# The token pass of a two-layer graph network on one core: statistics for four tiles at a time, expert weights between output stores, smaller last batches

## Chip, core and metric

The kernel runs on one core of a Trainium2 chip. The metric is device microseconds of one execution. The core has TensorE for matrix products (PE; its weight loads are PEld), VectorE (DVE), ScalarE (ACT), GpSimd (POOL), and SyncE (SP), which here only issues DMAs; 16 DMA engines move the data. Each engine works through its own queue in order and waits for others by semaphores.

## The reference

The reference is a network of two layers over 6250 tokens (nodes) of 256 features and 200000 edges. Layer 0 adds a relational graph convolution and a linear-attention mixer, then a sliced attention; layer 1 adds a graph convolution and a second mixer, then a mixture of eight experts. Only that last block matters here:

```python
xn = _layernorm(x)                                # before it: layer 1's graph step and mixer
x = x + graph1(xn) + mixer1(xn)
tokens = _layernorm(x)
probs = softmax(tokens @ router_w.T)              # 8 experts
rw, re = top_k(probs, 2); rw = rw / max(rw.sum(), 1e-12)
out = tokens
for e in range(8):
    h = gelu(tokens @ w1[e] + b1[e])
    out = out + combine[:, e:e+1] * (h @ w2[e] + b2[e])
x = x + out
```

`combine` holds a token's two weights `rw` at its two experts `re`, and zero elsewhere.

## The kernel before

The tokens lie in 49 tiles of 128 (the last has 106). The work goes in phases, and at each phase's end every engine waits for all. Two long phases gather rows of a table for all edges (POOL issues the gathers), with the dense products beside them. The two phases' parts at issue here are the start of the second gather phase, and the last phase, which has three parts:

**The token pass.** All five engines run loops over `first_tiles()`, which yields steps `u` and, for each, up to five tile numbers: `u`, `u-1` and so on, so that one tile passes through the engines in successive steps. `acc` holds, for each tile, the sum of the layer times the node's degree; `rdeg` is one over the degree. In step `u`:

- VectorE forms three coefficients of tile `ta = u-2` (L1910, L1911, L1912) from the power that POOL made, then the statistics of tile `u` (L1914, L1916) and its scaled variance (L1918). In some steps it also runs a part of `route`.
- POOL raises that variance to the power -0.5 (L951), and issues one waiting scatter (L937).
- ScalarE writes `x + tokens` of tile `ta` into one of the four buffers `c_x34` (L1194), overwrites the tile in `acc` with the normalised token (L1196), copies the transposed tile `tb = u-3` out of PSUM (L1201) and the router's results of tile `tc = u-4` (L1204).
- TensorE multiplies tile `tc` by the router's weights (L2382), then transposes tile `tb` (L1963).
- SP stores `c_x34` of each tile into `out` (L828). Before the first store it has issued the loads of all expert weights, `w1` and `w2`, 2 MB each (L816, L817), the biases (L818, L819), and 14 stores that zero spare tiles of the table by expert (L824).

`BATCH` splits the tiles into batches. Behind a batch's router results, `route(b_, part)` chooses the two experts of each token in four parts on VectorE, one part a step: the first expert (L1850 to L1860), the second (L1863 to L1868), the weights (L1872 to L1874, behind an exponential on ScalarE, L1209), and the rows in the table (L1879 to L1881, behind the rank matmuls L2369 to L2373 on TensorE). Then POOL scatters the batch's tiles to the table `xn_4_by_expert`, one DMA for each tile and choice. The last batch is routed behind the loop; `tables()` then computes which tile of the table belongs to which expert (to L1903).

**The experts.** SP zeroes the rows behind each expert's last token (L833) and loads 112 table tiles in turn (L848); TensorE, ScalarE and VectorE compute the expert, and POOL adds the result to `out` (L963). Between the adds of the first 41 tiles POOL issues the scatters of the second choice.

The order within an engine is the order of the code. A buffer is reused when its reader has signalled: before L1194 ScalarE waits, from the fifth tile on, for the store that last read the same buffer:

```python
if due(ta - 3):
    act.wait_ge(*upto(f"s_out{ta % 4}", 16 * (ta // 4)))
```

## Time and profile before

| | us |
|---|---|
| median of 3 runs | 5498.62 (5491.9 to 5499.14) |
| the profiled execution | 5486.26 |
| its span | 5484.5 |
| PE busy in the span | 4069.0 (74%) |
| POOL busy | 3415.4 (62%) |
| DVE busy | 2568.0 (47%) |
| ACT busy | 1610.6 (29%) |
| token pass, first operation to the experts' first transposes | 5042 to 5190 |

Engine times are sums of instruction durations; a busy share is a mean over stages with different limits, so what a change in one stage is worth is read from the waits of that stage. Times of rows are microseconds from the span's start unless they say ns.

### The profile page before, as it was taken

The page shows a single profiled execution, that of the slowest core. Times are in us where ns is not written, and L with a number is a line of the kernel's source. Part 1 is how long each engine was busy: PE and PEld are TensorE (multiplying, and loading weights), DVE is VectorE, ACT ScalarE, POOL GpSimd, SP SyncE. Part 2 cuts the span into 40 slices and gives each one's busy share as a digit, 9 for nine tenths or more (in the row PEclk, how much of TensorE's full clock was granted, in tenths as well). Part 3 has the DMA queues.
Part 4 walks back from the last instruction along what each step waited for, and adds up shares of the span by engine and source line. Part 5 has one row for each costly group of instructions (what it writes and reads, how often), then busy time and mean ns, then how long its engine had stood idle before and what let it go on. Part 6 is the DMA issues. An engine that isn't in the chain of part 4 may idle for free.

```text
span 5484.5 us, 95070 instructions
## 1 busy us (share of the span) xinstructions
PE 4069.0 (74%) x18582; PEld 2913.6 (53%) x18583; DVE 2568.0 (47%) x8279; ACT 1610.6 (29%) x3841; POOL 3415.4 (62%) x3613
## 2 busy tenths in 40 slices
PE   4999777777777777776899767677766666665678
PEld 2555455556655555554556544455554444443557
DVE  6888655555555556665784322222211111112635
ACT  0222111111210000000223344455544444444534
POOL 0111477777777777777101477777777777775687
PEclk8999899998999889998999899989988888887599
DMA  2333455545455555554224433333333333334466
GB/s 79 133 126 126 130 139 143 140 140 142 143 146 160 160 159 160 161 156 128 84 73 135 132 113 113 112 112 113 112 113 112 113 113 113 114 108 133 128 121 105
DMA packets 398863, 691.25 MB, mean 126 GB/s; under 512 B 96400, under 2 KB 275392, under 8 KB 391796
## 3 DMA queue, kind: packets, MB, share of 16 engines
q0 software_dynamic: 171360, 435.98, 28.9%
q10 hardware_dynamic: 135244, 125.67, 7.9%
q1 hardware_dynamic: 92168, 128.55, 7.4%
q8 instruction: 37, 0.61, 0.0%
q14 instruction: 54, 0.44, 0.0%
HBM read 559.36 MB, written 130.78 MB: 126 GB/s over the span
## 4 chain that ended last, share of the span: by engine, by line
POOL 46%; issue 24%; PE 20%; DMA 5%; DVE 2%; SPq 1%; POOLq 1%; ACT 1%; ACTq 0%; DVEq 0%
POOL arena L693 45%; PE bank L2047 6%; DMA arena<-y_table,arena 3%; PE bank L2225 2%; PE bank L2275 2%; PE bank L2216 2%; PE bank L2030 1%; PE bank L1963 1%; PE bank L2414 1%; DMA out_x<-arena 1%; PE bank L2062 1%; PE bank L2382 1%; PE bank L2423 1%; PE bank L2287 1%; POOL out_x L963 1%
## 5 line engine op out<-in xcount | busy, mean ns | idle before, releaser
L2081 PE MATMUL bank<-arena 128*128 x7040 | 2046.0, 443 | 1076.8 <-SPq L518 843.4
L2081 PEld LDWEIGHTS bank<-arena 128*128 128x128 f32 x7040 | 1479.5, 219 | 1518.6 <-issue 1299.0
L693 POOL DMA_INDIRECT arena<-y_table,arena x1564 | 1492.6, 954 | 485.9 <-issue 462.5
L693 POOL DMA_INDIRECT arena<-z_table,arena x1564 | 1478.8, 946 | 492.3 <-issue 473.0
L1467 DVE TENSOR_TENSOR acc<-acc,bank 128x256 f32 x880 | 367.9, 418 | 1231.7 <-PE bank L2081 1215.2
L1149 ACT ACTIVATE arena<-iota,dl_t 128x128 f32<-128x128 f32 x1768 | 558.6, 387 | 263.1 <-PE bank L2343 260.8
L1511 DVE TENSOR_SCALAR arena<-iota,dl_t,arena 128x128 f32<-128x128 f32 x1764 | 501.0, 363 | 61.0 <-DVE arena L1506 32.9
L1153 ACT ACTIVATE arena<-arena,ones 128x512 f32<-128x512 f32 x442 | 318.9, 722 | 320.2 <-PE bank L2081 282.7
L895 POOL TENSOR_TENSOR arena<-arena,mhalf 128x1 f32<-128x1 f32 x49 | 50.1, 1023 | 510.7 <-DVE arena L1387 510.7
L2047 PE MATMUL bank<-arena 128*128 128x512 f32 x784 | 356.1, 608 | 7.8 <-issue 7.6
L1482 DVE TENSOR_SCALAR arena<-arena,node_at 128x512 bf16<-128x512 uint16 x443 | 163.9, 370 | 303.3 <-DMA arena<-dst_rows 292.7
L1391 DVE TENSOR_TENSOR arena<-iota,dl_t 128x512 bf16<-128x512 f32 x441 | 302.6, 686 | 6.3
L2047 PEld LDWEIGHTS bank<-arena 128*128 128x128 f32 x784 | 147.5, 193 | 178.3 <-issue 178.3
L1001 ACT ACTIVATE arena<-bank 128x512 f32<-128x512 f32 x196 | 117.3, 598 | 368.8 <-PE bank L2047 368.8
L1391 DVE TENSOR_TENSOR arena<-iota,typ_t 128x32 bf16<-128x32 f32 x884 | 175.5, 199 | 106.0 <-issue 98.2
L963 POOL DMA_INDIRECT out_x<-arena x112 | 174.9, 1561 | 62.0 <-issue 42.3
L2090 PEld LDWEIGHTS bank<-rc,arena 128*128 128x128 bf16 x1768 | 110.6, 102 | 166.1 <-issue 117.6
L1497 DVE TENSOR_TENSOR arena<-arena,bank 128x96 f32<-128x96 bf16 x441 | 109.2, 248 | 183.4 <-PE bank L2090 123.2
L1069 ACT ACTIVATE arena<-bank 128x256 f32<-128x256 f32 x49 | 18.9, 385 | 546.5 <-PE bank L2156 546.5
L1963 PE MATMUL bank<-ident,arena 128*128 128x128 f32 x616 | 124.4, 284 | 65.4 <-DMA arena<-xn_by_expert 51.1
L916 POOL TENSOR_TENSOR arena<-arena,mhalf 128x1 f32<-128x1 f32 x49 | 26.9, 549 | 222.0 <-DVE arena L1387 222.0
L2090 PE MATMUL bank<-rc,arena 128*128 x1768 | 115.5, 177 | 66.6 <-DVE arena L1497 50.2
(397 smaller groups left out, 5069.7 us busy)
## 6 DMA issues: line engine op xcount, KB each, us to landing
arena<-dst_rows ACTq DMA_DIRECT2D x444, 128.0 KB
y_table<-arena SPq DMA_DIRECT2D x49, 1024.0 KB
arena<-xn_t ACTq DMA_DIRECT2D x196, 128.0 KB
arena<-y_table,arena POOLq DMA_INDIRECT x1564
arena<-z_table,arena POOLq DMA_INDIRECT x1564
arena<-xn_by_expert SPq DMA_DIRECT2D x112, 129.5 KB, 2.5
xn_t<-arena ACTq DMA_DIRECT2D x98, 128.0 KB, 3.8
slice_weights_t<-arena ACTq DMA_DIRECT2D x49, 256.0 KB, 2.0
```

The lines of the kernel that those rows point to most:

```text
L693: pool.indirect_dma_start(out=ring[:, at_:at_ + C], out_offset=None, in_=table, in_offset=bass.IndirectOffsetOnAxis(ap=idx_s[:, k:k + 1], ...
L963: pool.indirect_dma_start(out=out[:, :], out_offset=bass.IndirectOffsetOnAxis(ap=s_x[h].bitcast(I32)[:, C:C + 1], axis=0), in_=s_y[h % 4], ...
L1149: act.activation(sq[:, j, :], iota[:, :], ACT.Square, scale=-1.0, bias=span(dl_t, g * GRP + j, 1)).then_inc(sem("g1_sq"), 1)
L1153: act.activation(oh[h], sq, ACT.Relu, scale=-1.0, bias=ones[:, 0:1]).then_inc(sem("g1_oh"), 1)
L1391: return dve.tensor_tensor(v, iota[:, 0:wide].unsqueeze(1).broadcast_to([P, GRP, wide]), span(values, g * GRP, GRP).unsqueeze(2).broadcast ...
L1467: dve.tensor_tensor(at(acc, w), at(acc, w), bank[h % 2][:, 0:C], ALU.add).then_inc(sem(pre + "_add"), 1)
L1482: dve.tensor_scalar(oht[h], drow[h], col(node_at, g), None, ALU.is_equal).then_inc(sem("g0_oh"), 1)
L1511: dve.tensor_scalar(woh[b_][:, j, :], iota[:, :], span(dl_t, g * GRP + j, 1), wgt[b_][:, j:j + 1], ALU.is_equal, ALU.mult).then_inc(sem("g ...
L1963: last = pe.transpose(dst_[:, P * k:P * k + P], src_[:, P * k:P * k + P], ident[:, :])
L2047: last = mm(bank[b_][:, :], xnt[s_][:, P * k:P * k + P], w_all[:, k, 512 * b_:512 * b_ + 512], start=k == 0, stop=k == KC - 1)
L2081: last = mm(bank[h % 2][:, 0:C], lhs[:, j, :], rows_, start=j == 0, stop=j == GRP - 1)
L2090: last = mm(bank[7][:, 3 * R * j:3 * R * (j + 1)], oht[h][:, P * j:P * j + P], at(rc3, w), start=True, stop=True)
```

## The change

1. **Groups of four.** `QUAD = (2, 3, 4, 4, ...)` groups the tiles. VectorE forms variances and POOL powers for a whole group (`c_veps`, `c_rstd`), and VectorE two coefficient rows (`c_shift`, `c_both`) instead of three columns per tile. The variance is no longer scaled by `rdeg` squared: `c_eps` is EPS times the degree squared. `SCALE_AT[t]` is the step in which tile `t` is scaled: 3, 4, 6, 7, 8, 10, 11, 12, and from there `t + 5`. A group's coefficients are due one step after the step behind its last tile's statistics: steps 3, 6, 10, 14, and so on to 50.
2. **The router's results** are copied from PSUM by VectorE, in the step of the router matmuls, instead of by ScalarE.
3. **Weights.** `w1` and `w2` are loaded one expert at a time, 256 KB each: `w1[e]` behind the store of tile `5e + 2`, `w2[e]` behind that of tile `5e + 4`.
4. **Buffers.** `c_x34` has eight buffers, and a store has 8 semaphores for 4.
5. **Batches** are (8, 8, 8, 7, 6, 5, 4, 3) for (8, 8, 8, 8, 8, 6, 3). The first part of `route` of a batch comes three steps after its last tile is scaled (`route_at`): steps 15, 23, 31, 38, 44, 49, 53.
6. **Constants** of the routing are computed on VectorE at the start of the second gather phase, ahead of its wait for the key and value weights.

```diff
-BATCH = (8, 8, 8, 8, 8, 6, 3)
+BATCH = (8, 8, 8, 7, 6, 5, 4, 3)
...
+QUAD = (2, 3) + (4,) * 11
...
+SCALE_AT = []
+for t_ in range(NT):
+    SCALE_AT.append(max([QFIRST[QUAD_OF[t_]] + QUAD[QUAD_OF[t_]] + 1] + [u_ + 1 for u_ in SCALE_AT[-1:]]))
+STEPS = SCALE_AT[-1] + 8
...
-            for u in range(NT + 12):
-                yield [u - k if 0 <= u - k < NT else None for k in range(5)], u
+            for u in range(STEPS):
+                scaled = [SCALE_AT.index(u - k) if u - k in SCALE_AT else None for k in range(3)]
+                yield u if u < NT else None, scaled, u
+
+        def route_at(b_):
+
+            return SCALE_AT[BFIRST[b_] + BATCH[b_] - 1] + 3
...
-            sp.dma_start(w1_sb, w1.rearrange("e (k p) n -> p e k n", p=P)).then_inc(sem("w_moe_in"), 16)
-            sp.dma_start(w2_sb, w2.rearrange("e (k p) n -> p e k n", p=P)).then_inc(sem("w_moe_in"), 16)
...
-                sp.dma_start(out[t * P:t * P + r, :], c_x34[t % 4][0:r, :]).then_inc(sem(f"s_out{t % 4}"), 16)
+                sp.dma_start(out[t * P:t * P + r, :], c_x34[t % 8][0:r, :]).then_inc(sem(f"s_out{t % 8}"), 16)
+                if t % 5 == 2 and t // 5 < NE:
+                    sp.dma_start(w1_sb[:, t // 5, :, :], w1[t // 5, :, :].rearrange("(k p) n -> p k n", p=P)).then_inc(sem("w_moe_in"), 16)
+                if t % 5 == 4 and t // 5 < NE:
+                    sp.dma_start(w2_sb[:, t // 5, :, :], w2[t // 5, :, :].rearrange("(k p) n -> p k n", p=P)).then_inc(sem("w_moe_in"), 16)
...
-                if t is not None:
-                    pool.wait_ge(*upto("c_var", t + 1))
-                    pool.tensor_tensor(c_rstd[:, t:t + 1], c_veps[:, t:t + 1], mhalf[:, 0:1], ALU.pow).then_inc(sem("c_rstd"), 1)
+                if t is not None and t == QFIRST[QUAD_OF[t]] + QUAD[QUAD_OF[t]] - 1:
...
+                    pool.wait_ge(*upto("c_var", q + 1))
+                    pool.tensor_tensor(c_rstd[:, sl], c_veps[:, sl], mhalf[:, 0:QUAD[q]], ALU.pow).then_inc(sem("c_rstd"), 1)
...
-                    act.wait_ge(*upto("c_small", 3 * (ta + 1)))
-                    if due(ta - 3):
-                        act.wait_ge(*upto(f"s_out{ta % 4}", 16 * (ta // 4)))
+                    act.wait_ge(*upto("c_small", 2 * (QUAD_OF[ta] + 1)))
+                    if due(ta - 7):
+                        act.wait_ge(*upto(f"s_out{ta % 8}", 16 * (ta // 8)))
...
-                if tc is not None:
-                    act.wait_ge(*upto("c_r_mm", tc + 1))
-                    act.activation(logits[:, tc, :], bank[6 + tc % 2][:, 0:8], ACT.Copy).then_inc(sem("c_r"), 1)
...
-                if ta is not None:
-                    dve.wait_ge(*upto("c_rstd", ta + 1))
...
+                for q in range(NQ):
+                    if u == QFIRST[q] + QUAD[q] + 1:
+                        sl = slice(QFIRST[q], QFIRST[q] + QUAD[q])
+                        dve.wait_ge(*upto("c_rstd", q + 1))
+                        dve.scalar_tensor_tensor(c_shift[:, sl], c_mv[:, sl, 0], -1.0, c_rstd[:, sl], ALU.mult, ALU.mult).then_inc(sem("c_small"), 1)
+                        dve.tensor_tensor(c_both[:, sl], c_rstd[:, sl], rdeg[:, sl], ALU.add).then_inc(sem("c_small"), 1)
...
+                if tc is not None:
+                    dve.wait_ge(*upto("c_r_mm", tc + 1))
+                    dve.tensor_copy(logits[:, tc, :], bank[6 + tc % 2][:, 0:8]).then_inc(sem("c_r"), 1)
+                for b_ in range(NBT - 1):
+                    if 0 <= u - route_at(b_) < 4:
+                        route(b_, u - route_at(b_))
```

On SP, at the start of the token pass, this is the order before (`in_w` are the expert weights, `in_b` the biases, `xn_by_expert` the table):

```order
L816 DMA arena<-in_w 128x16x256
L817 DMA arena<-in_w 128x16x256
L818 DMA arena<-in_b 128x16
L819 DMA arena<-in_b 128x2048
L824 DMA xn_by_expert<-arena 128x259 x14
L828 DMA out_x<-arena 128x256 x48
```

and this after:

```order
L832 DMA arena<-in_b 128x16
L833 DMA arena<-in_b 128x2048
L838 DMA xn_by_expert<-arena 128x259 x14
L842 DMA out_x<-arena 128x256 x3
L844 DMA arena<-in_w 128x2x256
L842 DMA out_x<-arena 128x256 x2
L846 DMA arena<-in_w 128x2x256
```

The weight loads, first in the row, now stand in pieces behind the third and the fifth store of each five.

On VectorE, in the middle of the pass, behind part 1 of `route`, this is the order before, for one step and the next coefficients:

```order
L1914 BN_STATS arena<-acc 128x6
L1916 BN_AGGR arena<-arena 128x2
L1918 TENSOR_SCALAR arena<-arena 128x1
L1872 TENSOR_SCALAR arena<-arena 128x8
L1873 RECIPROCAL acc<-arena 128x8
L1874 TENSOR_TENSOR acc<-arena,acc 128x8
L1910 TENSOR_TENSOR arena<-arena,rdeg 128x1
L1911 TENSOR_SCALAR arena<-arena 128x1
L1912 TENSOR_SCALAR arena<-arena,rdeg 128x1
```

and this after (L1936 is the copy of the router's results, L1920 and L1921 are a group's coefficients):

```order
L1924 BN_STATS arena<-acc 128x6
L1926 BN_AGGR arena<-arena 128x2
L1936 COPY arena<-bank 128x8
L1881 TENSOR_SCALAR arena<-arena 128x8
L1882 RECIPROCAL acc<-arena 128x8
L1883 TENSOR_TENSOR acc<-arena,acc 128x8
L1920 SCALAR_TENSOR_TENSOR arena<-arena 128x4
L1921 TENSOR_TENSOR arena<-arena,rdeg 128x4
```

The copy, which waits for TensorE's matmuls of the step, now stands ahead of the routing and of the coefficients of the next four tiles.

## Rows read from the trace of the kernel before

**Rows 1.** Stretches: length; PE, PEld, DVE, ACT, POOL busy; clock; DMA share; GB/s.

```profile
5058.00:5069.00 11.00, 0.00 (x0) 0.00 (x0) 3.96 (x21) 0.19 (x1) 2.19 (x4) 0.50 1.00 217
...
5110.00:5140.00 30.00, 24.32 (x110) 18.40 (x110) 25.12 (x123) 22.71 (x60) 23.65 (x30) 0.50 0.38 132
```

**Rows 2.** SP's issues by line, ns min/median/max; landing of L824's, then of L833's.

```profile
L818 SPq DMA_DIRECT2D arena<-in_b x1: 5793/5793/5793, 5044.6 to 5044.6; - x1
...
L824 SPq DMA_DIRECT2D xn_by_expert<-arena x14: 430/432/1042, 5051.0 to 5057.8; - x14
...
DMA to landing us min/median/max: 8.7/9.9/10.8
...
DMA to landing us min/median/max: 2.5/3.9/7.2
```

**Rows 3.** Timeline of ScalarE and TensorE: start, length, operation, idle before and its releaser.

```profile
5048.17 0.60 ACT L1194 ACTIVATE arena<-acc,arena 128x256 f32<-128x256 f32 x1 [0.68 <-DVE arena L1912]
...
5068.81 0.60 ACT L1194 ACTIVATE arena<-acc,arena 128x256 f32<-128x256 f32 x1 [17.05 <-DMA out_x<-arena]
...
5051.74 1.02 PE L2382 MATMUL bank<-arena 128*128 128x8 f32 x4 [0.47 <-ACT arena L1201]
...
5070.36 1.02 PE L2382 MATMUL bank<-arena 128*128 128x8 f32 x4 [17.08 <-ACT arena L1201]
```

**Rows 4.** The chain that ended last: start, length, what.

```profile
5058.48 10.24 DMA out_x<-arena
...
5152.69 1.02 PE bank L2382 x4
...
5156.99 1.02 PE bank L2382 x4
5158.01 0.53 PE bank L1963 x2
5158.57 0.39 ACT arena L1201
5159.00 1.02 PE bank L2382 x4
```

**Rows 5.** Timeline of VectorE around the four parts of one batch's routing.

```profile
5146.70 0.22 DVE L1850 TENSOR_REDUCE arena<-arena 128x8 f32<-128x64 f32 x1 [0.17 <-ACT arena L1204]
...
5148.39 0.15 DVE L1910 TENSOR_TENSOR arena<-arena,rdeg 128x1 f32<-128x1 f32 x1
...
5149.62 0.21 DVE L1863 TENSOR_TENSOR arena<-arena 128x64 f32<-128x64 f32 x1
...
5151.16 0.15 DVE L1910 TENSOR_TENSOR arena<-arena,rdeg 128x1 f32<-128x1 f32 x1
...
5152.84 0.17 DVE L1872 TENSOR_SCALAR arena<-arena 128x8 f32<-128x8 f32 x1 [0.36 <-ACT arena L1209]
...
5153.57 0.16 DVE L1910 TENSOR_TENSOR arena<-arena,rdeg 128x1 f32<-128x1 f32 x1
...
5155.18 0.29 DVE L1879 TENSOR_TENSOR arena<-bank,arena 128x128 f32<-128x128 f32 x1 [0.28 <-PE bank L2373]
```

**Rows 6.** Groups by line in the pass: busy us, mean ns, idle before.

```profile
L1914 DVE BATCH_NORM_STATS2 arena<-acc 128x6 f32<-128x256 f32 x49 | 20.5, 418 | 0.0
...
L1916 DVE BATCH_NORM_AGGREGATE arena<-arena 128x2 f32<-128x6 f32 x49 | 8.9, 182 | 1.7
```

**Rows 7.** Timeline of the pass's end on ScalarE, SP and POOL.

```profile
5164.09 0.18 ACT L1204 ACTIVATE arena<-bank 128x8 f32<-128x8 f32 x1 [1.04 <-PE bank L2382]
...
5175.97 4.08 SPq L833 DMA_DIRECT2D xn_by_expert<-arena  x8
...
5188.14 0.96 POOL L937 DMA_INDIRECT xn_by_expert<-acc,arena  x1 [0.30 <-issue]
...
5198.52 1.62 POOL L963 DMA_INDIRECT out_x<-arena  x1 [9.42 <-DVE arena L1937]
```

**Rows 8.** Timeline of VectorE at the start of the second gather phase.

```profile
3073.09 1.22 DVE L1716 TENSOR_REDUCE arena<-arena 128x16 f32<-128x1024 f32 x1 [10.98 <-DMA arena<-in_mix_wkv_t]
```

More of the change, by code:

```diff
@@ L60 @@
 BMAX = max(BATCH)
+QUAD = (2, 3) + (4,) * 11
+NQ = len(QUAD)
+QFIRST = tuple(sum(QUAD[:q]) for q in range(NQ))
+QUAD_OF = tuple(q for q in range(NQ) for _ in range(QUAD[q]))
+SCALE_AT = []
+for t_ in range(NT):
+    SCALE_AT.append(max([QFIRST[QUAD_OF[t_]] + QUAD[QUAD_OF[t_]] + 1] + [u_ + 1 for u_ in SCALE_AT[-1:]]))
+STEPS = SCALE_AT[-1] + 8
 CAPT = NT + 1
@@ L143, in build @@
             take_turns(lane, then_, 0)
-        for j in range(4):
-            take_turns(f"load_{j}" if j < 2 else f"store_c_{j - 2}", f"s_out{j}", 0)
+        for j, lane in enumerate(("load_0", "load_1", "store_c_0", "store_c_1")):
+            take_turns(lane, f"s_out{j}", 0)
         for step_ in ("g0", "g1"):
@@ L433, in build @@
         d_t1 = ar.take(4 * C).rearrange("p (j n) -> p j n", j=4)
+        desc8 = ar.take(8)
+        base16 = ar.take(16)
+        base3 = ar.take(16, BF16, 3)
+        base_f = ar.take(16, FP32, 3)
+        base_p = ar.take(16, BF16, 3)
+        upto8 = ar.take(64).rearrange("p (e j) -> p e j", j=8)
+        own_row = ar.take(2)
+        c_eps = ar.take(NT)
         kv_at = ar.at
@@ L466, in build @@
         c_rstd = ar.take(NT)
[L467 removed]
+        c_shift = ar.take(NT)
+        c_both = ar.take(NT)
         posf = ar.take(BMAX * 2).rearrange("p (t k) -> p t k", k=2)
@@ L487, in build @@
         ar = Arena(after_c)
-        c_x34 = [ar.take(C) for _ in range(4)]
         c_x4t = [ar.take(C) for _ in range(2)]
@@ L501, in build @@
         s_x = [ar.take(XW) for _ in range(SPB)]
+        c_x34 = [ar.take(C) for _ in range(8)]
+        ar = Arena(s_at)
         s_t = [ar.take(C) for _ in range(4)]
         s_y = [ar.take(C) for _ in range(4)]
+        assert ar.at <= after_norm0, ar.at
         ar = Arena(0)
@@ L969, in _ @@
                 scatter(t, 1)
-            for j in range(4):
-                pool.wait_ge(*upto(f"s_out{j}", 16 * len(range(j, NT, 4))))
+            for j in range(8):
+                pool.wait_ge(*upto(f"s_out{j}", 16 * len(range(j, NT, 8))))
             for q in range(NSH):
@@ L1712, in _ @@
                 return
+            row8 = iota[:, 0:8]
+            chain(dve.tensor_tensor(c_eps, degm[:, :], degm[:, :], ALU.mult))
+            chain(dve.tensor_scalar(c_eps, c_eps, EPS, None, ALU.mult))
+            chain(dve.tensor_scalar(tri_b[:, :], iota[:, :], pcol[:, 0:1], None, ALU.is_gt))
+            chain(dve.tensor_scalar(desc8, row8, -1.0, 8.0, ALU.mult, ALU.add))
+            for k in range(2):
+                chain(dve.tensor_scalar(base16[:, 8 * k:8 * k + 8], row8, float(CAPT * P), float(k * RH * P), ALU.mult, ALU.add))
+                chain(dve.tensor_scalar(own_row[:, k:k + 1], pcol[:, :], float(k * RH), None, ALU.add))
+            chain(dve.tensor_copy(base_f, base16[0:3, :]))
+            chain(split3(base3, base_f, base_p))
+            chain(dve.tensor_tensor(upto8, row8.unsqueeze(1).broadcast_to([P, 8, 8]), row8.unsqueeze(2).broadcast_to([P, 8, 8]), ALU.is_le))
+            chain(dve.memset(tile_exp[:, 0:2], 0))
             dve.wait_ge(*upto("w_kv_in", 16))
@@ L1916, in _ @@
                     dve.bn_aggr(c_mv[:, t, :], c_stats[t % 2]).then_inc(sem("c_ag"), 1)
-                    dve.wait_ge(*upto("c_ag", t + 1))
-                    dve.tensor_scalar(c_veps[:, t:t + 1], c_mv[:, t, 1:2], rdeg2[:, t:t + 1], EPS, ALU.mult, ALU.add).then_inc(sem("c_var"), 1)
-                if t in (3, 5):
-                    route_tables((t - 3) // 2)
-                for b_ in range(NBT):
-                    part = u - (BFIRST[b_] + BATCH[b_] + 5)
-                    if b_ < NBT - 1 and 0 <= part < 4:
-                        route(b_, part)
+                    if t == QFIRST[q] + QUAD[q] - 1:
+                        sl = slice(QFIRST[q], t + 1)
+                        dve.wait_ge(*upto("c_ag", t + 1))
+                        dve.tensor_tensor(c_veps[:, sl], c_mv[:, sl, 1], c_eps[:, sl], ALU.add).then_inc(sem("c_var"), 1)
+                if u == 2:
+                    chain(dve.memset(seen[:, 0, :], 0.0))
+                    chain(dve.memset(pick[:, NT - 1, :, :], 0.0))
+                if tc is not None:
[4 more added lines that the diff above has]
+                        route(b_, u - route_at(b_))
             route(NBT - 1, 0)
@@ L2374, in ranks @@
                 last.then_inc(sem("r_rank_mm"), 1)
-            for (_, _, _, tb, tc), u in first_tiles():
+            for _, (_, tb, tc), u in first_tiles():
                 if tc is not None:
```

60 lines of the change are left out of this document (16 added, 44 removed).

## The prediction

> **What bounds the kernel now.** I read the busy times by stretch [rows 1], then SP's issues of the last token pass [rows 2] (the loops over `first_tiles`, from 5042 us until the experts begin at 5190 us), its timelines [rows 3, 5] and its part of the chain [rows 4]. The pass takes 148 of 5484.5 us, and the change edits little outside it. Three things are to be seen.
>
> First, ScalarE's fifth tile waits 17.05 us for a store of `out` [rows 3]. `c_x34` has four buffers, so tile 4 needs tile 0's store landed. That store is issued only at 5058.48 and lands 10.24 us later [rows 4]: SP first issues both 2 MB weight loads, the biases and 14 zero stores, and DMA is full until then (a busy share of 1.00 and 217 GB/s from 5058 to 5069 [rows 1]).
>
> Second, after it the pass runs on a ring of two engines. A tile costs 1.02 (router matmuls L2382) + 0.53 (transposes L1963) + 0.39 (ScalarE's copy L1201) + 0.07 of handing over = 2.01 us, from 5156.99 to 5159.00 [rows 4]. ScalarE has some 0.4 us of room in it: a copy ends at 5158.96, two scalings of 0.60 [rows 3] near 5160.2, the next transposes near 5160.6 [rows 4]. VectorE is outside the ring and runs ahead of it. TensorE's granted clock is 0.50 there, so 1.2 GHz, although TensorE is busy 24.32 us in 30 [rows 1].
>
> Third, nothing after the pass can take a gain away: POOL, whose scatters and adds set the beat of the first experts, waits 9.42 us for the first expert result [rows 7], and the rest moves with that.
>
> **The change part by part.** The profiled execution took 5486.26 us, 1.76 around a span of 5484.5; the median of the runs shown is 5498.62, that is 12.36 more. The change touches a stretch whose waits have fixed causes, so I take microseconds of the trace off the median.
>
> *Weights between stores, eight buffers: -16.6 us.* In the ring, the matmuls of tile 3 start 18.62 us after tile 2's (5051.74 to 5070.36 [rows 3]) where 2.01 is ordinary: 16.6 lost. Now b1, b2 and the zero stores stand ahead of the first store: 1.0 + 14 x 0.13 = 2.9 MB. At the 217 GB/s of rows 1 that is 13 us. Issuing takes 0.43 (as L824's) to 5.79 (its own, behind full queues) for b1, 0.43 for b2 and 14 x 0.47 with the gaps [rows 2], so 7.4 to 12.8. Store 0 can thus land between 5052 and 5058, with 2.5 us after the last issue [rows 2]. Tile 8 needs it, at about 5061.4 (below). No wait is left, with 3 us to spare at the worst end. The 16 loads of 256 KB take SP about 0.43 each between stores that come every 2.01 us, and they pass nothing but stores; the last goes behind store 39, nine tiles before the end. In bytes, two loads per five tiles add 0.52 MB in 10 us, 52 GB/s on top of 132 [rows 1]: less than the 217 that DMA carried when full.
>
> A rule of the Trainium skill speaks against this (DMA: Bandwidth & Descriptors, section Bandwidth: batch DMAs to 1 MiB or more; its section Anatomy of one DMA puts about 2.0 us on each and then its bytes at 436 GB/s). An estimate by it is 2.6 us for a 256 KB load. What the rows show of that is rival 5.
>
> *Groups of four: start-up +1.9 us.* The list `SCALE_AT` has holes: no tile is scaled in steps 5 and 9, and VectorE must copy a tile's router result before it forms the next group's coefficients. By hand: tiles 0 and 1 scale from 5045.0 and 5046.2; ScalarE is free for tile 0's copy at 5047.4, its matmuls end at 5048.8, VectorE copies (0.2, below) and forms two small results (L1910, of one column, takes 0.15 [rows 5]; two with up to four columns, one behind the other, 0.34), and tile 2 scales at 5049.7 against 5048.17 now [rows 3]. The same happens once more before tile 5 (5056.5). From there tile 7 scales at 5059.4 and tile 8 at 5061.4. Now, without the wait, tile 4 would stand near 5051.65 and tile 7 at 5057.7. Hence +1.7, taken as 1.9; between 1 and 3.
>
> *Fewer VectorE and POOL operations: 0.* Four small operations per tile (the shortest 0.15 us [rows 5]) become three per group, and POOL's 49 powers become 13. Neither engine is in the ring, so this buys only cover for the next item. Were VectorE the bound, it would be worth about 0.7 us a tile.
>
> *Router copy moved to VectorE: +2.5 us.* This is the risk. VectorE now follows the ring step by step, and the parts of `route` stand in it. They hold it for 1.69, 1.54 and 0.73 us (from L1850, L1863 and L1872 to the L1910 behind each [rows 5]); part 3, three operations too, I take as 0.73. A plain step is 0.42 + 0.18 for statistics [rows 6] and the copy, between 0.15 (L1910 [rows 5]) and 0.29 (a read of PSUM sixteen times as large, L1879 [rows 5]), taken as 0.2. Let M be the end of a step's router matmuls. Part 0 ends at M + 1.9, part 1 at M + 4.3, part 2 at M + 5.8, part 3 at M + 7.3, while the ring's matmuls of the next steps end at M + 2.0, 4.0 and 6.0. When a group's coefficients are due behind part 2 (batches 1 and 2, steps 26 and 34), they are ready at 5.8 + 0.34 + 0.1 = 6.2, or 2.2 us behind that step's matmuls; ScalarE would have begun at 1.0 and can absorb 0.4. So 0.8 us is lost. Behind part 1 (batch 4, step 46) it is 1.3, behind part 0 (batch 5, step 50) 1.0, behind part 3 (batch 3, step 42) 0.3; in batch 0 the table load, which costs the ring about 1 us there already, covers it. Together 4.2. Four of these overlap the 0.27 us by which a batch's rank matmuls delay the ring anyway (two beats of 4.30 from 5152.69 to 5156.99, where 4.02 is ordinary [rows 4]), and the last batches' parts work on fewer elements. I take 2.5, between 0 and 4.2. Behind the new wait stand VectorE's statistics and routing; ScalarE and, a step later, TensorE wait for them.
>
> *One batch more, the last ones smaller: +0.3.* Eight rank blocks for seven: 0.27. The end of the pass stays as it was: from the last router result at 5164.09 VectorE finishes the second-last batch, routes a last one of 3 tiles as now, and builds the tables, until SP issues the zero stores at 5175.97 [rows 7]. POOL now issues scatters back to back until 5189.1 [rows 7], 1.27 us each. With 13 powers for 49 and one scatter per 2.01 us step, the 49th goes out near 5163 and the last near 5174; neither holds the experts, due near 5175. If POOL's queue stayed as it is, 2 to 3 us of the gain would be gone.
>
> *Zero stores at the end: -0.4.* The last of eight lands up to 7.2 us after its issue, beside scatters [rows 2, 7]. About three scatters fewer run beside them: 0.4 MB, at 217 GB/s 1.8 us; between 0 and -1.8, taken near 0, as the stores themselves are 1 MB.
>
> *Constants moved before the gather: 0.* About 3 us of small VectorE operations now run while VectorE waits 10.98 us for a weight load [rows 8]. Without that cover they would delay the first gather body by as much.
>
> Sum: -16.6 + 1.9 + 2.5 + 0.3 - 0.4 = **-12.3**. 5498.6 - 12.3 = **5486.3**. With all ends: -16.6 + 1 + 0 + 0.3 - 1.8 = -17.1 and -16.6 + 3 + 4.2 + 0.3 = -9.1, so 5481.5 to 5489.5.
>
> **The rivals.** *1, the lag is larger.* If the groups come 1 to 1.5 us later than by hand (the read of PSUM, the handing over), six batches lose 6 to 9 us on top of 4.2: 5493 to 5498. For it: a step with part 0 holds VectorE for 2.5 us where the ring gives 2.01. Against: it has about four plain steps a batch to recover. *2, the wait stays.* If store 0 lands after 5061.4, every microsecond comes back; the first zero stores land 8.7 to 10.8 us after issue now [rows 2], and one of 10.8 at the latest issue gives 4 us: 5490. Against: 4 MB less ahead of it. *3, slower: VectorE enters the ring for good.* A tile's matmuls wait for the copy two tiles back, about 2.0 us of slack; once VectorE's lag passes that, `route` goes into the ring whole: 4.7 us x 7 batches = 33, with -16.6 + 1.9 + 0.3 - 0.4 gives +18: 5517. By hand the copy in part 2's step comes 1.0 late, half of the slack. *4, the clock rises.* At 2.4 GHz ScalarE's 0.60 + 0.60 + 0.39 [rows 3, 4] bounds a tile at some 1.65 us: 41 tiles x 0.36 = 15 less, 5471. Against: the same matmuls ran at 0.50 for the pass. *5, SP's queue overlaps nothing.* At the shortest landing read for such a store, 2.5 us [rows 2], 65 transfers take 162 us against 98 for the ring: 64 more, 5550. Against: eight stores of 0.13 MB issued within 4.08 us, the last landing at most 7.2 later [rows 2, 7], 1.4 us each.
>
> By the page's rule that queue would take 16 x 2.6 + 49 x 2.3 = 154 us, an estimate on the same side; the eight stores do not agree with it as a rate for a stream.
>
> **How the numbers follow.** Forecast 0.62, rival 1 0.22, rival 2 0.06, rival 3 0.04, rival 4 0.04, rival 5 0.02. A measurement of this kernel can tell about 0.2%, 11.0 us, from no change, so below 5487.6 is faster. The forecast lies close to that line; 0.53 of its 0.62 I put beyond it. Faster: 0.53 + 0.04 = 0.57. Same: 0.09 + 0.22 + 0.06 = 0.37. Slower: 0.06. The range takes in the bounds and the nearer half of rivals 1 and 2: 5480 to 5495.
>
> **What would show it.** Right: no wait of ScalarE's `c_x34` scaling for `out`; first store landed before 5061; a beat of 2.01 us with extra time only where a group follows a part of `route`, 0 to 1.5 us each; holes near the third and sixth tile; zero stores about 12 us earlier; a granted clock of 0.50. Wrong: ScalarE waiting for coefficients in every group, a second wait on a store, POOL still scattering when the first expert result stands, or a second half that does not move with the first.

## The result and the profile after

| | before | after |
|---|---|---|
| median | 5498.65 us (5491.9 to 5501.09, 16 runs) | 5483.73 us (5476.78 to 5487.3, 16 runs) |
| ratio | 1 | 0.9973 [0.9965, 0.9981] |

The change saves 14.9 us; 12.3 were forecast. The two profiled spans, 5484.5 and 5481.8 us, do not show it: in the profiled execution of the changed kernel the pass begins 11.06 us later. Over the profiled executions of all kernels below its start lies between 5042.03 and 5052.42 us where the small constants were not moved, and between 5042.43 and 5053.09 where they were, so this spread is not the change's. So every time below is counted from SP's first issue of the token pass (5042.03 before, 5053.09 after).

SP's part of the timeline after: start, length, engine, line, what, times merged.

```profile
5053.09 0.37 SPq L832 DMA_DIRECT2D arena<-in_b  x1
...
5053.98 7.87 SPq L838 DMA_DIRECT2D xn_by_expert<-arena  x14
5061.89 1.47 SPq L842 DMA_DIRECT2D out_x<-arena  x3
5063.41 0.45 SPq L844 DMA_DIRECT2D arena<-in_w  x1
```

The first store of `out` is issued 8.80 us into the pass (16.45 before: 5058.48 [rows 4] less 5042.03), behind the two biases and the 14 zero stores. The view of the two lines that issue stores and expert weights (ns min/median/max, first and last start; then us from issue to landing):

```profile
L842 SPq DMA_DIRECT2D out_x<-arena x49: 311/332/607, 5061.9 to 5155.3; - x49
...
DMA to landing us min/median/max: 1.7/2.4/5.4
```

```profile
L844 SPq DMA_DIRECT2D arena<-in_w x8: 435/437/456, 5063.4 to 5132.8; - x8
...
DMA to landing us min/median/max: 2.7/3.0/7.5
```

The longest landing, 5.4 us, is that of the sixth store; for the first five the trace has none. What it does show is that ScalarE waits for no store in the whole pass, though tile 8 comes for store 0's buffer at 18.32 (5071.41): the 17.05 us of [rows 3] are gone. The stretch of the ring has the busy times PE, PEld, DVE, ACT, POOL, then clock, DMA share and GB/s:

```profile
5090.00:5120.00 30.00, 23.83 (x108) 17.95 (x107) 18.93 (x92) 21.84 (x47) 17.55 (x19) 0.50 0.57 178
```

Against the second of [rows 1] VectorE is busy 18.9 of 30 us where it was 25.1, and POOL 17.6 where it was 23.7; the router matmuls keep their 2.01 to 2.02 us a tile, at the same clock of 0.50 (1.2 GHz). The end of the pass, by POOL and SP:

```profile
5170.41 1.58 POOL L955 DMA_INDIRECT xn_by_expert<-acc,arena  x1 [0.31 <-issue]
...
5171.55 5.63 SPq L851 DMA_DIRECT2D xn_by_expert<-arena  x8
5184.31 4.07 SPq L866 DMA_DIRECT2D arena<-xn_by_expert  x8
...
5195.13 1.62 POOL L983 DMA_INDIRECT out_x<-arena  x1 [12.96 <-DVE arena L1952]
```

The first is the 49th scatter. The zero stores begin 15.48 us earlier than before, the first add 14.45 us earlier (142.04 for 156.49 [rows 7]), the span's end 13.8. The gain is made before the zero stores, and the experts move with it.

### The profile page after: what moved, and what is told of

Read it like the earlier page. It is cut to its first block, busy times and chain, and to the rows that moved or that the text cites. A ratio compares the mean times of both kernels' runs of the same rounds, so it can differ in the third digit from the quotient of the medians.

```text
span 5481.8 us, 94912 instructions
## 1 busy us (share of the span) xinstructions
PE 4097.7 (75%) x18584; PEld 2930.7 (53%) x18585; DVE 2554.4 (47%) x8190; ACT 1607.4 (29%) x3793; POOL 3409.6 (62%) x3577
## 4 chain that ended last, share of the span: by engine, by line
POOL 45%; issue 24%; PE 20%; DMA 6%; DVE 2%; SPq 1%; ACT 1%; POOLq 1%; ACTq 0%; DVEq 0%
POOL arena L709 45%; PE bank L2062 6%; DMA arena<-y_table,arena 3%; PE bank L2240 2%; PE bank L2290 2%; PE bank L2231 2%; PE bank L2045 1%; PE bank L1978 1%; DMA out_x<-arena 1%; PE bank L2429 1%; PE bank L2077 1%; PE bank L2397 1%; PE bank L2302 1%; PE bank L2438 1%; POOL out_x L983 0%
## 5 line engine op out<-in xcount | busy, mean ns | idle before, releaser
L1021 ACT ACTIVATE arena<-bank 128x512 f32<-128x512 f32 x196 | 117.3, 598 | 367.5 <-PE bank L2062 367.5
L1089 ACT ACTIVATE arena<-bank 128x256 f32<-128x256 f32 x49 | 18.9, 385 | 552.7 <-PE bank L2171 527.6
```

## The experiments

The theory: the gain is the wait behind the weights on SP's queue; the other edits come to about nothing, because the pass runs on the ring of router matmuls, transposes and ScalarE's copy. Its rival: fewer operations on VectorE and POOL, a lighter ScalarE, or earlier scatters carry a good part. A beat is the time from the start of one tile's router matmuls to that of the next tile's. The marks of all kernels, in us after SP's first issue of the pass, are starts in the timeline less that of SP's first row (in e7, e8 and e11 one row holds the eight router matmuls of the last two tiles; the mark is the start of the fifth):

| kernel | last router matmuls | zero stores | first expert load | first add | ratio to before |
|---|---|---|---|---|---|
| before | 121.00 | 133.94 | 145.75 | 156.49 | 1 |
| after | 105.77 | 118.46 | 131.22 | 142.04 | 0.9973 [0.9965, 0.9981] |
| e1_loads | 110.14 | 122.95 | 132.88 | 143.72 | 0.9980 [0.9971, 0.9989] |
| e2_buffers | 111.81 | 124.64 | 135.14 | 145.89 | 0.9986 [0.9977, 0.9995] |
| e3_head | 112.54 | 125.18 | 138.08 | 148.73 | 0.9987 [0.9978, 0.9996] |
| e4_single | 107.67 | 120.39 | 130.46 | 141.47 | 0.9976 [0.9967, 0.9985] |
| e5_batches | 105.28 | 118.08 | 129.26 | 140.18 | 0.9974 [0.9963, 0.9984] |
| e6_actcopy | 105.29 | 117.76 | 130.21 | 140.91 | 0.9974 [0.9964, 0.9985] |
| e7_turned | 90.90 | 104.25 | 114.72 | 126.34 | 0.9948 [0.9934, 0.9961] |
| e8_turned_single | 98.72 | 111.89 | 122.65 | 133.95 | 0.9959 [0.9946, 0.9973] |
| e9_both | 105.05 | 117.92 | 127.97 | 138.86 | 0.9974 [0.9964, 0.9984] |
| e10_zero | 105.04 | 117.89 | 127.74 | 138.57 | 0.9972 [0.9962, 0.9982] |
| e11_deeper | 81.10 | 95.34 | 107.18 | 118.10 | 0.9930 [0.9916, 0.9943] |

The ratios resolve some 0.1%, 5 us; the marks up to the zero stores resolve tenths. Behind the zero stores there is a spread of 3 us: to the first load it is 9.85 to 12.90 us in kernels whose code there is the same.

**e1_loads**: the weights alone, in the kernel before.

```diff
-            sp.dma_start(w1_sb, w1.rearrange("e (k p) n -> p e k n", p=P)).then_inc(sem("w_moe_in"), 16)
-            sp.dma_start(w2_sb, w2.rearrange("e (k p) n -> p e k n", p=P)).then_inc(sem("w_moe_in"), 16)
...
                 sp.dma_start(out[t * P:t * P + r, :], c_x34[t % 4][0:r, :]).then_inc(sem(f"s_out{t % 4}"), 16)
+                if t % 5 == 2 and t // 5 < NE:
+                    sp.dma_start(w1_sb[:, t // 5, :, :], w1[t // 5, :, :].rearrange("(k p) n -> p k n", p=P)).then_inc(sem("w_moe_in"), 16)
+                if t % 5 == 4 and t // 5 < NE:
+                    sp.dma_start(w2_sb[:, t // 5, :, :], w2[t // 5, :, :].rearrange("(k p) n -> p k n", p=P)).then_inc(sem("w_moe_in"), 16)
```

> The kernel before with one edit: the expert weights come as 16 loads of 256 KB between the stores of `out`; four buffers, single tiles, old batches and ScalarE's router copy stay. Theory (the gain is the wait behind 4 MB of weights on SP's queue): of the 16.6 us that tile 3's router matmuls lose, at most about 2 stay, because store 0, issued some 9 us into the pass, lands near 11.5 where tile 4 wants it near 9.6. First add of the experts about 140 to 143 us after SP's first issue of the pass (156.49 before, 142.04 in the changed kernel); time 13 to 17 us under the kernel before, so ratio 0.9970 to 0.9976. Rival (fewer operations on VectorE and POOL, the lighter ScalarE or the earlier scatters carry half of the gain): first add near 149, ratio about 0.9987.

The timeline of SP and ScalarE:

```profile
5056.23 1.50 SPq L826 DMA_DIRECT2D out_x<-arena  x3
...
5063.44 0.60 ACT L1196 ACTIVATE arena<-acc,arena 128x256 f32<-128x256 f32 x1 [6.19 <-DMA out_x<-arena]
```

A miss: 6.2 us of the wait stay, not 2. Store 0 goes out at 8.7 but lands only at 15.9, 7.2 us later; 2.5 was taken, the shortest landing of [rows 2]. The last router matmuls come 10.9 us earlier, not 15.

**e2_buffers**: eight buffers alone, weights at the head.

```diff
-                sp.dma_start(out[t * P:t * P + r, :], c_x34[t % 4][0:r, :]).then_inc(sem(f"s_out{t % 4}"), 16)
+                sp.dma_start(out[t * P:t * P + r, :], c_x34[t % 8][0:r, :]).then_inc(sem(f"s_out{t % 8}"), 16)
...
-                    if due(ta - 3):
+                    if due(ta - 7):
```

> The kernel before with one edit: eight `c_x34` buffers for four; the weight loads stay whole at the head of SP's queue. Theory: the wait only moves from tile 4 to tile 8, since store 0 still lands about 26 us into the pass; four tiles of 2.01 us are saved, so one long wait of about 9 us of ScalarE for `out` is left, the first add stands near 148.5 us after SP's first issue, and the time is about 8 us under the kernel before (ratio about 0.9985). Rival (the buffers alone do it, since the store of tile 0 lands sooner when ScalarE isn't held): no long wait, first add near 140, ratio 0.9970.

ScalarE's one long wait, in its timeline:

```profile
5074.56 0.60 ACT L1197 ACTIVATE arena<-acc,arena 128x256 f32<-128x256 f32 x1 [7.22 <-DMA out_x<-arena]
```

The wait has moved to tile 8 and shrunk to 7.2 us: store 0 lands at 25.6, as behind the weights before (26.8). The last router matmuls come 9.2 us earlier. The kind of wait is the one expected; it is 1.8 us shorter than the 9 expected, and the first add stands at 145.89, not near 148.5.

**e3_head**: the changed kernel, with the weights whole at the head again.

```diff
+            sp.dma_start(w1_sb, w1.rearrange("e (k p) n -> p e k n", p=P)).then_inc(sem("w_moe_in"), 16)
+            sp.dma_start(w2_sb, w2.rearrange("e (k p) n -> p e k n", p=P)).then_inc(sem("w_moe_in"), 16)
             sp.dma_start(b1_c, b1.rearrange("p (e k) -> p e k", k=KC)).then_inc(sem("w_moe_in"), 16)
```

> The changed kernel with both 2 MB weight loads put back whole at the head of SP's queue; groups, eight buffers, VectorE's copy and the eight batches stay. Theory: store 0 lands again near 26 us into the pass, tile 8 wants it near 18 to 19, so about 7 to 8 us of wait come back: first add near 149 to 150 us after SP's first issue, time about 7 us above the changed kernel and 7 to 8 under the kernel before (ratio about 0.9986). Rival (the gain is in groups, copy and batches): the time stays at the changed kernel's, ratio 0.9973.

```profile
5073.16 0.60 ACT L1212 ACTIVATE arena<-acc,arena 128x256 f32<-128x256 f32 x1 [7.28 <-DMA out_x<-arena]
```

In this row of ScalarE's timeline tile 8 waits 7.3 us, until 25.7; it wanted the buffer at 18.4. The last router matmuls are 6.8 us later than in the changed kernel, with groups, copy and batches all in place. The rival, that the gain is in these, falls.

**e9_both**: the kernel before with the edits of e1 and e2 together, and nothing else.

> The kernel before with two edits and no other: the weights as 16 loads between the stores of `out`, and eight `c_x34` buffers. Theory (these two together remove the whole wait, each alone a part; everything else in the change comes to about nothing): no long beat of the router matmuls, last ones 104.3 to 104.8 us after SP's first issue of the pass (121.0 less 16.6), first add 139 to 142, ratio to before 0.9967 to 0.9976, the changed kernel's within the error. Rival (groups, VectorE's copy and batches add to the gain): first add 144 or later, ratio above 0.9978.

The whole gain is there, and the last router matmuls, at 105.05 (104.3 to 104.8 expected), are 0.7 us earlier than in the changed kernel. TensorE's timeline at the third and fourth tile:

```profile
5061.00 1.02 PE L2387 MATMUL bank<-arena 128*128 128x8 f32 x4 [0.47 <-ACT arena L1206]
...
5063.66 1.03 PE L2387 MATMUL bank<-arena 128*128 128x8 f32 x4 [1.12 <-ACT arena L1206]
```

One beat is 2.66 us. It lay hidden in the 18.62 of [rows 3]: of the 16.6 us "lost", 0.65 was the old kernel's own start-up. What can be won there is 121.00 - 105.05 = 15.95. The weights alone win 10.9 and the buffers alone 9.2, so the two overlap.

**e10_zero**: e1_loads, with the 14 zero stores moved too; four buffers.

```diff
-            for k in range(2):
-                for j in range(SPARE):
-                    first = (k * RH + NE * CAPT + j) * P
-                    sp.dma_start(xs_d[first:first + P, :], zero_t).then_inc(sem(f"x4_zero{k}"), 16)
             for t in range(NT):
...
+                if 20 <= t < 20 + 2 * SPARE:
+                    k, j = divmod(t - 20, SPARE)
+                    first = (k * RH + NE * CAPT + j) * P
+                    sp.dma_start(xs_d[first:first + P, :], zero_t).then_inc(sem(f"x4_zero{k}"), 16)
```

> The kernel before with the weights between the stores as in e1_loads, four buffers, and the 14 zero stores moved as well: one behind each of the stores of tiles 20 to 33. Theory (what held store 0 in e1_loads were the 14 zero stores of 0.13 MB and the biases, issued ahead of it): store 0 goes out as soon as tile 0 is scaled, some 4 us into the pass, and lands within 3 us, or up to 7 behind the bias of 1 MB; tile 4 wants it near 9.6; the long beat goes or stays under 3 us in place of 7.77, the last router matmuls stand 104.3 to 105.5 us after SP's first issue, first add 139 to 142, ratio to before 0.9967 to 0.9976. So the eight buffers would not be needed. Rival (the store itself lands late whatever is ahead of it): a beat of 5 us or more, last router matmuls 108 or later.

```profile
5055.90 3.62 SPq L822 DMA_DIRECT2D out_x<-arena  x3
```

SP's timeline has store 0 at 3.5, and no wait for a store is left; the marks are those of e9. What held it in e1 were the zero stores ahead of it. With the loads split and the queue in that order the second set of four buffers buys nothing.

**e4_single**: the changed kernel with groups of one, `QUAD = (1,) * NT`.

> The changed kernel with groups of one tile for groups of four: VectorE and POOL again work out each tile's coefficients by itself, 49 times. Theory (VectorE and POOL are outside the ring, so the groups buy nothing): the two holes at the third and sixth tile go, 0.5 us each; against that VectorE, which now also copies the router's results, has 0.5 to 0.7 us more to do in each step, and where a part of `route` stands in a step its lag grows; first add between 141 and 144 us after SP's first issue, time within 2 us of the changed kernel (ratio 0.9970 to 0.9977). Rival (groups are what keeps VectorE out of the ring once it holds the copy): the beat of the router matmuls grows by 0.3 us or more over many tiles, first add 150 or later, ratio 0.9987 or more.

The first add is in the range, but the reason given is half wrong. The holes are gone and the first router matmuls stand 0.8 us earlier, yet the last are 1.9 later. TensorE and ScalarE where a batch is routed:

```profile
5088.45 1.02 PE L2397 MATMUL bank<-arena 128*128 128x8 f32 x4 [0.47 <-ACT arena L1221]
5091.06 1.02 PE L2397 MATMUL bank<-arena 128*128 128x8 f32 x4 [1.07 <-ACT arena L1221]
5093.56 1.02 PE L2397 MATMUL bank<-arena 128*128 128x8 f32 x4
...
5089.51 0.60 ACT L1214 ACTIVATE arena<-acc,arena 128x256 f32<-128x256 f32 x1 [1.11 <-DVE arena L1921]
```

Two beats of 2.61 and 2.50 in a batch of eight stand where the changed kernel has one of 2.31. With the copy on VectorE, its lag behind `route` reaches ScalarE in nearly every batch; groups of four hide most of that. At the tenth tile the single groups are still 1.75 us ahead (22.78 for 24.53), so from there on the groups save 3.65.

**e5_batches** and **e6_actcopy**: the changed kernel with the old `BATCH`, and with the router copy back on ScalarE.

```diff
-BATCH = (8, 8, 8, 7, 6, 5, 4, 3)
+BATCH = (8, 8, 8, 8, 8, 6, 3)
```

> The changed kernel with the seven batches of the kernel before (8, 8, 8, 8, 8, 6, 3). Theory (one batch more costs the ring about 0.3 us, and scatters that start earlier don't hold the experts): last router matmuls 0 to 0.5 us earlier than in the changed kernel (105.77 us after SP's first issue of the pass), zero stores within 1 us of 118.5, first add 140 to 142.5; time within 1.5 us of the changed kernel, ratio to before 0.9970 to 0.9976. Rival (the shorter last batches are what lets the scatters end in time): the 49th scatter goes out 3 us or more later than the zero stores and the first add stands at 145 or later, ratio 0.9979 or more.

```diff
                     act.activation(c_x4t[tb % 2], bank[4 + tb % 2][:, 0:C], ACT.Copy).then_inc(sem("c_x4t"), 1)
+                if tc is not None:
+                    act.wait_ge(*upto("c_r_mm", tc + 1))
+                    act.activation(logits[:, tc, :], bank[6 + tc % 2][:, 0:8], ACT.Copy).then_inc(sem("c_r"), 1)
...
-                    dve.wait_ge(*upto("c_r_mm", tc + 1))
-                    dve.tensor_copy(logits[:, tc, :], bank[6 + tc % 2][:, 0:8]).then_inc(sem("c_r"), 1)
```

> The changed kernel with the copy of the router's result back on ScalarE. Theory (ScalarE has about 0.4 us of room in each turn of the ring, the copy takes 0.17 there): the beat stays 2.01 us; the holes at the third and sixth tile (2.52 now) shrink, since VectorE no longer waits for a router result before a group's coefficients; the two waits of ScalarE for coefficients in the last batches (0.90 and 0.94) go. Last router matmuls 1 to 2 us earlier than 105.77 after SP's first issue, first add 139.5 to 142; time 0 to 2 us under the changed kernel, ratio to before 0.9968 to 0.9974. Rival (taking the copy off ScalarE is part of the gain): a beat above 2.05 us or a first add at 144 or later, ratio 0.9977 or more.

Each ends the router matmuls 0.5 us earlier than the changed kernel: neither edit earns anything here, and e6 gives back less than the 1 to 2 us expected. In e6 the two waits of the last batches go. For batch 4 TensorE's timeline there has

```profile
5129.53 1.02 PE L2397 MATMUL bank<-arena 128*128 128x8 f32 x4 [0.48 <-ACT arena L1221]
5131.59 1.00 PE L2397 MATMUL bank<-arena 128*128 128x8 f32 x4
```

2.06 us, for 2.50 in the changed kernel. The expected shrinking of the holes is a miss: they are 2.68 there, for 2.52. So VectorE's copy does not make them. In the changed kernel's timeline

```profile
5059.68 0.15 DVE L1921 TENSOR_TENSOR arena<-arena,rdeg 128x3 f32<-128x3 f32 x1
...
5060.05 0.39 ACT L1221 ACTIVATE arena<-bank 128x256 f32<-128x256 f32 x1 [1.63 <-PE bank L1978]
5060.33 0.59 ACT L1214 ACTIVATE arena<-acc,arena 128x256 f32<-128x256 f32 x1
```

the group's coefficients are ready at 5059.83, half a microsecond before ScalarE scales. The empty step puts that scaling behind ScalarE's copy of the tile before, which waits 1.63 us for TensorE.

**e7_turned** and **e8_turned_single**: the ring itself. TensorE's transposes come ahead of the router matmuls in each step; e8 has groups of one as well.

```diff
             for _, (_, tb, tc), u in first_tiles():
+                if tb is not None:
+                    pe.wait_ge(*upto("c_x4", tb + 1))
...
+                    transposes(bank[4 + tb % 2], acc[:, tb, :]).then_inc(sem("c_x4_t"), 1)
                 if tc is not None:
                     pe.wait_ge(*upto("c_x4t", tc + 1))
...
-                    transposes(bank[4 + tb % 2], acc[:, tb, :]).then_inc(sem("c_x4_t"), 1)
```

> The changed kernel with TensorE's two groups of a step turned: the transposes of the tile just scaled come ahead of the router matmuls of the tile before. Theory (the pass runs on a ring: router matmuls, transposes, ScalarE's copy, and again): with the turn TensorE's router matmuls no longer wait for the copy of the transposes just ahead of them, and the ring is cut. Then a tile costs the larger of ScalarE's 0.60 + 0.60 + 0.39 with gaps and TensorE's 0.53 + 1.02 with gaps, 1.62 to 1.70 us for 2.01; with VectorE in part above that where `route` stands. Over some 43 tiles 12 to 17 us less to the last router matmuls (89 to 94 us after SP's first issue); POOL's 57 scatters of 1.27 us may then be late, so 8 to 16 us less at the first add (126 to 134); ratio to before 0.9943 to 0.9958. Rival (no ring, TensorE or VectorE bounds the tile): beat stays near 2.0, ratio 0.9973.

> The same turned order with groups of one tile for groups of four. Theory (groups are worth something only where VectorE is near the bound): VectorE then has about 0.4 us more in each tile (24.5 us busy in 30 before against 18.9 in the changed kernel, 15 tiles), so about 1.9 us a tile with `route` against a beat of some 1.65; it becomes the bound, the mean beat is 1.8 to 1.95, and the first add stands 6 to 12 us later than with groups; ratio to before 0.9955 to 0.9972. Rival (groups buy nothing in the turned order either): within 1.5 us of the turned kernel with groups.

The timeline of e7, in a plain stretch, where a batch is routed, and for ScalarE at tile 8 (5064.62):

```profile
5077.48 0.86 PE L2402 MATMUL bank<-arena 128*128 128x8 f32 x4
...
5078.88 0.86 PE L2402 MATMUL bank<-arena 128*128 128x8 f32 x4
...
5087.10 0.29 PE L2384 MATMUL bank<-arena,tri_b 128*128 128x128 bf16 x1 [1.57 <-DVE arena L1877]
...
5064.62 0.60 ACT L1214 ACTIVATE arena<-acc,arena 128x256 f32<-128x256 f32 x1 [0.45 <-DMA out_x<-arena]
...
5077.12 0.59 ACT L1214 ACTIVATE arena<-acc,arena 128x256 f32<-128x256 f32 x1
5077.74 0.60 ACT L1216 ACTIVATE acc<-acc,arena 128x256 f32<-128x256 f32 x1
5078.24 0.36 ACT L1221 ACTIVATE arena<-bank 128x256 f32<-128x256 f32 x1
5078.51 0.59 ACT L1214 ACTIVATE arena<-acc,arena 128x256 f32<-128x256 f32 x1
...
5088.53 0.60 ACT L1214 ACTIVATE arena<-acc,arena 128x256 f32<-128x256 f32 x1 [2.21 <-DVE arena L1921]
```

The ring is cut: a plain tile takes 1.39 us for 2.01, less than the 1.62 to 1.70 expected, since ScalarE's next operation starts before the last one's recorded end. And it takes something back that was not in the beat expected: VectorE's lag behind `route` now holds ScalarE 2.2 us and the rank matmuls 1.6. A trace of the old wait returns too: tile 8 comes for its buffer before store 0 has landed, and ScalarE waits 0.45 us for it (2.85 in e8). The last router matmuls come 14.9 us earlier, the first add 15.7. Without groups (e8) the first add is 7.6 us later: the groups, worth little on the ring, are worth that much once it is cut.

**e11_deeper**: e7 with one step more of room for VectorE.

```diff
-    SCALE_AT.append(max([QFIRST[QUAD_OF[t_]] + QUAD[QUAD_OF[t_]] + 1] + [u_ + 1 for u_ in SCALE_AT[-1:]]))
+    SCALE_AT.append(max([QFIRST[QUAD_OF[t_]] + QUAD[QUAD_OF[t_]] + 2] + [u_ + 1 for u_ in SCALE_AT[-1:]]))
...
-                if u == route_at(b_) + 4:
+                if u == route_at(b_) + 5:
...
-                    if 0 <= u - route_at(b_) < 4:
-                        route(b_, u - route_at(b_))
+                    if u - route_at(b_) in (0, 1, 2, 4):
+                        route(b_, (0, 1, 2, 2, 3)[u - route_at(b_)])
...
-                    if u == route_at(b_) + 2:
+                    if u == route_at(b_) + 3:
                         ranks(b_)
```

> The changed kernel with TensorE's order turned, and VectorE given one more step of room: a tile is scaled one step after its group's coefficients are formed, and the rank matmuls, the last part of `route` and the scatters come one step later. Theory (in the turned kernel VectorE's lag behind `route` holds ScalarE 2.2 us and TensorE's rank matmuls 1.6 us a batch): those waits shrink to under 1 us, the mean beat goes from 1.76 to 1.5 to 1.6 us, the last router matmuls from 90.2 to 79 to 85 us after SP's first issue. But POOL's scatters bound what follows: the first goes out near 30, 49 at 1.27 us with the powers between end near 101 to 104, where they ended at 106.6; so the first add stands only 2 to 5 us earlier than the turned kernel's 126.34, ratio to before 0.9938 to 0.9948. Rival (no bound on POOL): first add 114 to 118, ratio 0.9925 to 0.9933. Rival (the deeper pipe costs as much at its start as it saves): first add at 126 or later.

This is the fastest kernel, 0.9930 [0.9916, 0.9943] of before: some 39 us less. Beside the one at its start, ScalarE has three waits for coefficients, 2.2 us together (eight of 11.6 in e7), and the last router matmuls start at 81.1, a mean beat of 1.57 us (1.5 to 1.6 expected). Its windows row of the ring, and the waits of SP at the pass's end (line, for what: us in total, times, longest):

```profile
5090.00:5120.00 30.00, 27.62 (x143) 25.58 (x144) 23.98 (x124) 27.28 (x62) 23.07 (x24) 0.50 0.78 238
```

```profile
SPq L856 <- DMA xn_by_expert<-acc,arena: 7.1, 1, 7.1
```

TensorE and ScalarE are nearly full there. POOL is the next bound, as expected: of the gaps between its 24 instructions in this row all but two (0.72 and 0.87) are 0.31 us or less, and SP waits 7.1 us for the landing of scatters (5.5 in e7). The 49th scatter,

```profile
5147.24 1.58 POOL L955 DMA_INDIRECT xn_by_expert<-acc,arena  x1 [0.30 <-issue]
```

goes out at 100.2 (101 to 104 expected). But the bound costs less than expected: the first add at 118.1 is 3 us earlier than the range, and the ratio is in that of the rival without such a bound (0.9925 to 0.9933).

## Why the prediction was right, and where not

Forecast 5486.3, measured 5483.73: faster, as said, and for the reason said. The terms came out so, counted at the last router matmuls unless another mark is named:

**Weights and buffers, -16.6: right in its mechanism, 0.65 too large.** With either half alone (e1, e2), or with the weights put back (e3), a part of the wait is there; the two together (e9) give -15.95. The failing step is "16.6 lost" against a beat of 2.01, though without the wait that tile has a beat of 2.66. The landing of store 0 was forecast between 5052 and 5058, in the pass 10 to 16 us. With the same transfers ahead of it, it came at 15.9 in e1 and, where ScalarE waited for it, at 16.8, 16.4 and 16.3 in e7, e8 and e11: at the late end or just behind it. The step that failed there is "2.5 us after the last issue", which was 7.2 in e1 and 8.4 in e7. Tile 8 wanted the buffer at 18.4 (e3), for 19.4 forecast. So a margin was there, of about 2 us for the 3 forecast at the worst end, and with four buffers there would have been none.

**Groups' start-up, +1.9: measured about 0.** Two holes of 0.51 are there, at the third and sixth tile as said. But the step "Now, without the wait, tile 4 would stand near 5051.65" gave the kernel before no start-up loss of its own; e9 shows 0.81 (beats of 2.17 and 2.66), and its first router matmuls start at 5.52 where single groups in the changed kernel start at 4.60 (e4). Against those the groups do cost 1.75 at the tenth tile; against e9, 0.07. And "VectorE must copy a tile's router result before it forms the next group's coefficients" is not the cause, as e6 shows.

**Fewer VectorE and POOL operations, 0 but cover for the copy: right.** e4 shows the cover: 3.65 us from the tenth tile on, 1.9 net of the start-up. In e8, where the ring is cut, it is 7.6 at the first add.

**Router copy on VectorE and one batch more, +2.5 and +0.3: measured 0.5.** That much comes back when either is undone (e5, e6); no run undid both and nothing else. With the old batches nothing is lost to the copy: behind the table load e5 has one beat of 2.31 a batch, that of the rank matmuls, as the kernel before. With the new ones batches 4 and 5 lose 0.9 (beats of 2.50 and 2.45, against 2.06 and 2.02 in e6), and the smaller batches' rank matmuls give some 0.4 back. The prediction named the right groups and put 0.8, 0.8, 0.3, 1.3 and 1.0 on batches 1 to 5; the first three lose nothing. The failing step is the adding up of recorded lengths: coefficients behind part 1 at M + 4.3 + 0.34 + 0.1. The timeline after, for batch 4 (M is 5135.74 + 1.03 = 5136.77):

```profile
5135.74 1.03 PE L2397 MATMUL bank<-arena 128*128 128x8 f32 x4 [0.47 <-ACT arena L1221]
...
5139.00 0.13 DVE L1936 COPY arena<-bank 128x8 f32<-128x8 f32 x1
5139.06 0.20 DVE L1872 TENSOR_TENSOR arena<-arena 128x48 f32<-128x48 f32 x1
...
5140.46 0.16 DVE L1920 SCALAR_TENSOR_TENSOR arena<-arena 128x4 f32<-128x4 f32 x1
5140.53 0.16 DVE L1921 TENSOR_TENSOR arena<-arena,rdeg 128x4 f32<-128x4 f32 x1
...
5140.73 0.60 ACT L1214 ACTIVATE arena<-acc,arena 128x256 f32<-128x256 f32 x1 [0.90 <-DVE arena L1921]
```

The coefficients are ready at M + 3.9, not 4.7: a copy of "0.2" delays what follows by 0.06 to 0.08, two coefficients by 0.15, and the parts of a batch of 6 tiles are shorter than those of 8. The Trainium skill says why a recorded length is no distance (Perfetto Trace Analysis, Summary: the profiler window per engine type): for VectorE and ScalarE it runs from the ALU's start to the write's acknowledgement. These rows agree, 0.13 recorded and 0.06 to the next start.

**Zero stores, -0.4: not gained in the profiled pair; "neither holds the experts": nearly so.** The 49th scatter and the last went out at 117.3 and 128.1, some 4 us ahead of the forecast's 5163 and 5174. SP's waits at the pass's end, after and then before (line, for what: us in total, times, longest):

```profile
SPq L607 <- DMA xn_by_expert<-arena: 5.5, 1, 5.5
SPq L856 <- DMA xn_by_expert<-acc,arena: 0.9, 1, 0.9
```

```profile
SPq L838 <- DMA xn_by_expert<-acc,arena: 5.6, 1, 5.6
SPq L591 <- DMA xn_by_expert<-arena: 1.2, 1, 1.2
```

In both kernels the wait for the scatters (L856, L838) comes first, and the one for the zero stores (L607, L591) behind it. So before, the scatters held the experts for 5.6 us. After, they do so for 0.9, until 5178.1, and the zero stores hold them until 5183.6; the chain that ended last has the landing of the last one:

```profile
5176.71 6.87 DMA xn_by_expert<-arena
```

From the zero stores to the first load it took 12.76 us, where it was 11.81: 0.95 more, not 0.4 less. With 9.85 to 12.90 over the other kernels the term is not resolved. The three longest (this one, e3 and e6) all issued their eight stores slowly (5.63, 5.65 and 5.82 us where most took about 4) and waited 5.5 to 5.8 us for their landing, and why is open. **Constants, 0:** not tested by itself; the start of the pass has the same spread with and without them (see the result).

The errors partly cancelled: -16.6 was 0.65 too much, and the costs of 4.7 up to the last router matmuls came to 0.7 (105.77 - 105.05). Forecast to there was -11.9, measured -15.2.

**The rivals.** Rival 1, a larger lag, was wrong in the direction; it is e4 that comes near it. Rival 2, the wait that stays, is what e1 shows with four buffers, and e8 with eight once the ring is cut. Rival 3, VectorE in the ring, did not come at 2.01 us a tile; at 1.39 (e7) a part of it did. Rival 4: the clock stayed at 0.50, in e11 even with TensorE busy 27.6 of 30 us. The 1.39 us of e7 came at that clock, from the order alone; rival 4's bound of 1.65 was again a sum of lengths. Rival 5, the queue that overlaps nothing: the 49 stores and 16 loads start between 5061.9 and 5155.3 after, at the pace of the ring, and in e11 between 5055.5 and 5126.2, 70.7 us. By the fit in the Trainium skill (DMA: Bandwidth & Descriptors, section Anatomy of one DMA, for the path of GpSimd: about 2.0 us and then the bytes at 436 GB/s) the estimate for them, one behind the other, was 154 us. The trace does not agree with it as a rate for this stream. Against a rule of the Trainium skill (the same page, section Bandwidth: batch to 1 MiB or more), it was the two 2 MB loads at the head of the queue that cost time here: without them there the last router matmuls come 10.9 us earlier (e1).

## What to carry to other kernels

Read a long wait back to the queue: what stood ahead of the transfer that ended it may be moved, and e10 did with the split loads and the order of issues what the change did with twice the buffers. Whether the loads had to be split, or only moved, no run here tells; they were always both. A beat made of two engines in a ring gets no shorter by lightening a third; turning the order of the independent work on one of them cut it (e7), and then the lighter third engine was worth 7.8 us at the last router matmuls (e8) where it had been worth 1.9 (e4). Before a stall is credited with all of its length, ask what that place would cost without it.

## What the runs showed of the hardware

Lengths don't add: ScalarE's 0.59 + 0.60 + 0.36 us repeat every 1.39 (5077.12 to 5078.51). A power on POOL grows with its few columns. The view of groups by line after, mean ns behind the busy time:

```profile
L971 POOL TENSOR_TENSOR arena<-arena,mhalf 128x4 f32<-128x4 f32 x11 | 11.4, 1035 | 36.0 <-DVE arena L1930 36.0
...
L971 POOL TENSOR_TENSOR arena<-arena,mhalf 128x2 f32<-128x2 f32 x1 | 0.7, 726 | 0.9 <-DVE arena L1930 0.9
```

One column took 566 ns before (median of 49). Each further column costs some 0.15 us, so four in one instruction are not four for the price of one, but they are for less than that of two.
